# Causal attention: row-tiled transposes, two-chunk phases, and half of the row clips on ScalarE

**Profile.** One profiled execution on the slowest core, in us unless ns is written; L12 is line 12 of the kernel. 1 busy time (PEld: TensorE's weight loads), 2 busy tenths in 40 slices (PEclk: granted clock), 3 DMA queues, 4 the chain that ended last, 5 costly groups with the idle time before them and its releaser, 6 DMA issues. The chain is left out here.

```text
span 3846.4 us, 91300 instructions
## 1 busy us (share of the span) xinstructions
PE 3742.8 (97%) x36049; PEld 2621.6 (68%) x36049; DVE 2786.6 (72%) x5593; ACT 1637.7 (43%) x3138; POOL 843.2 (22%) x1486
## 2 busy tenths in 40 slices
PE   7999999999999999989999999999999999999999
PEld 3555555555555555568887788888888888788887
DVE  4444444444444444189999999999999999999996
ACT  3222222222222222046555555555555556555554
POOL 1333333333333333311111111111111111111110
PEclk9999999999999999989999999999999999999999
DMA  3111110111101110232222222223222223222221
GB/s 103 33 33 33 33 33 27 33 33 33 33 27 33 33 33 21 56 107 66 66 67 63 63 60 79 78 75 97 59 72 78 72 74 93 59 73 79 78 75 39
DMA packets 111180, 221.30 MB, mean 58 GB/s; under 512 B 8160, under 2 KB 85472, under 8 KB 102624
## 3 DMA queue, kind: packets, MB, share of 16 engines
q1 hardware_dynamic: 110816, 216.19, 19.2%
HBM read 165.70 MB, written 50.47 MB: 56 GB/s over the span
## 5 line engine op out<-in xcount | busy, mean ns | idle before, releaser
L802 ACT ACTIVATE probs<-ps_attn 128x512 f32<-128x512 f32 x2176 | 1183.8, 599 | 891.0 <-PE ps_attn L941 880.6
L941 PE MATMUL ps_attn<-ident,rows 128*128 128x128 f32 x8704 | 1165.1, 275 | 0.5
L941 PEld LDWEIGHTS ps_attn<-ident,rows 128*128 128x128 f32 x8704 | 986.6, 141 | 174.1 <-issue 59.4
L872 DVE TENSOR_SCALAR rows<-rows,row_max 128x1664 f32<-128x1664 f32 (+15 forms) x1024 | 801.4, 783 | 0.0
L795 POOL TENSOR_SCALAR_AFFINE_SELECT rows<-rows 128x128 f32<-128x128 f32 x1024 | 299.9, 293 | 1838.0 <-DVE rows L872 1838.0
L441 DVE TENSOR_TENSOR act<-ps,silu_w 128x512 f32<-128x512 f32 x256 | 175.2, 689 | 641.8 <-POOL silu_w L238 641.8
L953 PE MATMUL ps_attn<-probs,vx 128*32 128x128 f32 x17408 | 596.0, 274 | 0.0
L238 POOL TENSOR_TENSOR silu_w<-silu,weightT 128x512 f32<-128x512 f32 x256 | 338.5, 1322 | 1068.0 <-ACT silu L312 1067.2
L953 PEld LDWEIGHTS ps_attn<-probs,vx 128*32 128x32 f32 x17408 | 467.4, 110 | 116.6 <-issue 70.0
L863 DVE CUSTOM_DVE_ANT_0 rows<-ps_attn,early 128x1024 f32<-128x1024 f32 (+7 forms) x512 | 504.7, 986 | 29.9 <-PE ps_attn L927 24.1
L863 DVE CUSTOM_DVE_ANT_0 rows<-ps_attn,factor 128x1024 f32<-128x1024 f32 (+7 forms) x512 | 504.4, 985 | 17.4 <-PE ps_attn L927 12.0
(11 more groups left out here) (105 smaller groups left out, 2981.0 us busy)
## 6 DMA issues: line engine op xcount, KB each, us to landing
early<-table SPq DMA_DIRECT2D x32, 1024.0 KB, 19.2
factor<-table SPq DMA_DIRECT2D x32, 1024.0 KB, 19.2
q_parts<-early SPq DMA_DIRECT2D x96, 128.0 KB
k_parts<-early SPq DMA_DIRECT2D x96, 128.0 KB
early<-q_parts SPq DMA_DIRECT2D x32, 384.0 KB
early<-k_parts SPq DMA_DIRECT2D x64, 192.0 KB
qx<-q_parts SPq DMA_DIRECT2D x32, 384.0 KB
kx<-k_parts SPq DMA_DIRECT2D x64, 192.0 KB
```

The source lines that it names most:

```text
L802: nc.scalar.activation(dst, src, func, scale=scale).then_inc(t_read, 1)
L872: nc.vector.tensor_scalar(row, row, 0.0, top[:, s % NTOP:s % NTOP + 1], ALU.max, ALU.subtract).then_inc(row_done, 1)
L941: last = nc.tensor.transpose(bank_of("chunk", c)[:, at:at + P], rows[q][:, r, k * P:(k + 1) * P], ident[:])
```

**Old kernel.**

| what | value |
|---|---|
| median of three runs | 3848.01 us (3847.85 to 3848.57) |
| the profiled execution's own time | 3848.17 us |
| span of its profile | 3846.4 us |
| TensorE matmul busy | 3742.8 us, 97% |
| TensorE weight load busy | 2621.6 us, 68% |
| VectorE busy | 2786.6 us, 72% |
| ScalarE busy | 1637.7 us, 43% |
| GpSimd busy | 843.2 us, 22% |
| mean granted TensorE clock | 0.996 |

**Computes.**

```python
scores = relu(einsum('bhqd,bhkd->bhqk', q, k)) * R_hat[None]   # 4 x 16 heads, 2048 x 2048, head size 16
scores = where(causal, -inf, scores)
attn = softmax(scores / sqrt(hd), axis=-1)
ctx = einsum('bhqk,bhkd->bhqd', attn, v)
out = x + ctx @ Wo + bo + ffn(xn)
```

**Change tried.** Five things are changed at once, all in the attention.

- A 128 x 128 transpose becomes two of 64 rows, each with a 64 x 64 corner of the identity. The upper halves of a pair of chunks go to one PSUM bank and the lower halves to another, so that a bank holds 64 columns of each of eight blocks. ScalarE's exponent reads one such bank, again 128 x 512, and two of them make up a pair of chunks.
- A phase on TensorE's queue is one pair of chunks: its transposes, then scores and the value products of the pair before (`BATCH` 8 to 2).
- All scores are computed in four column strips of 32; before, those outside the batches of value products used the full width of 128.
- The tiles of groups `q` = 0 and 1, with 128 to 1,024 keys, are no longer clipped on VectorE. ScalarE does it in two passes over the row in SBUF, a Relu and an Identity with minus the maximum as its bias, after fixed chunks. VectorE's operation remains for groups 2 and 3. Each group needs one more small ScalarE operation for the negated maxima.
- A tile of more than 1,024 keys is divided into two slots at about its middle, and the scores are paced by an estimate of VectorE's work (`pace`) against the value products done.

```diff
-                        slots += [(len(tiles), k, min(SLOT, (t + 1) * P - k)) for k in range(0, (t + 1) * P, SLOT)]
+                        first = (t + 2) // 2 * P if (t + 1) * P > SLOT else (t + 1) * P
+                        slots += [(len(tiles), 0, first)] + [(len(tiles), first, (t + 1) * P - first)] * (first <= t * P)
...
+        ACT_QUADS = (0, 1)
+        by_act = [n for n, (u, q, r) in enumerate(tiles) if q in ACT_QUADS]
...
+            relu_at, less_at = ((-5, -3, -1, 1), (3, 5, 7, 9)) if q == 0 else ((11, 13, 15, 17), (19, 21, 23, 23))
...
+            second = SECOND_WORK + (k0 + kn) // 2 if ends_tile(s) and n not in clipped_at else 0
+            pace.append(pace[-1] + SLOT_WORK + kn + second)
...
-        BATCH, LAG_P, LAG_E, LAG_F = 8, 2, 1, 4
-        LEAD, T_SHARE = 84, 0.625
+        BATCH, LAG_P, LAG_E, LAG_F = 2, 2, 0, 4
+        LEAD = 0.68 * pace[-1] / NU
...
-            while made < NS and (key_blocks[made] <= progress + LEAD or c == NC - 1) and (made < 2 or row_free(made - 2) <= c):
+            while made < NS and (pace[made] <= progress * pace[-1] / NC + LEAD or c == NC - 1) and (made < 2 or row_free(made - 2) <= c):
...
-            ring.append(("chunk", c))
+            if c % 2:
+                ring += [("half", (c // 2, h)) for h in range(2)]
...
-            def exponent(c):
-                if c >= NPROB:
-                    act_e.wait_ge(pv_done, c - NPROB + 1)
-                read("chunk", c, probs[c % NPROB][:], bank_of("chunk", c), ACT.Exp, SM_SCALE)
+            def exponent(j, h):
+                if j >= NPAIR:
+                    act_e.wait_ge(pv_done, 2 * (j - NPAIR) + 2)
+                read("half", (j, h), probs[j % NPAIR][:, h, :], bank_of("half", (j, h)), ACT.Exp, SM_SCALE)
...
+                nc.scalar.activation(row, row, ACT.Relu).then_inc(relu_done, 1)
...
+                nc.scalar.activation(row, row, ACT.Identity, bias=less_top[:, i // QUAD % 2, r:r + 1]).then_inc(clipped, 1)
...
-                w = P // strips
...
-                    for a in range(0, P, w):
+                    for a in range(0, P, QW):
...
+            def transposed(j):
+                for c in (2 * j, 2 * j + 1):
+                    wait_for_rows(c)
+                for h in range(2):
+                    wait_for_bank(pe, "half", (j, h))
+                last = {}
+                for c in (2 * j, 2 * j + 1):
+                    u, half, blocks = chunks[c]
+                    for q, r, k in blocks:
+                        at = (QUAD * (c % 2) + strip(q, r)) * HALF
+                        for h, own in enumerate((slice(0, HALF), slice(HALF, P))):
+                            last[h] = nc.tensor.transpose(bank_of("half", (j, h))[:, at:at + HALF], rows[q][own, r, k * P:(k + 1) * P], ident[own, own])
...
-                transposed(c)
-                for s in slots_after[c]:
-                    scores(s)
+                if c % 2:
+                    transposed(c // 2)
                 for k in batch_after.get(c, ()):
+                    for s in slots_between[k]:
+                        scores(s)
                     output(k)
-                    for s in slots_between.get(k, ()):
-                        scores(s, strips=QUAD)
```

More of the change, by code:

```diff
@@ L570 @@
 NTB = 3
-NPROB = 12
+NPAIR = 6
+HALF = P // 2
 NTOP = 32
+SLOT_WORK = 75
+SECOND_WORK = 126
 def attention(nc, q_parts, k_parts, v_dram, y_dram, table, wo, ident, unit0, out):
@@ L591, in attention @@
         top = sb("row_max", [P, NTOP])
-        unused = sb("unused", [P, NTOP])
-        probs = [sb(f"probs{i}", [P, CHUNK]) for i in range(NPROB)]
+        less_top = sb("less_top", [P, 2, QUAD])
+        probs = [sb(f"probs{i}", [P, 2, CHUNK]) for i in range(NPAIR)]
         o_parts = [sb(f"o_parts{i}", [P, NQ, P]) for i in range(2)]
@@ L613, in attention @@
         t_psum, t_read = sem("t_psum"), sem("t_read")
+        negated, relu_done, clipped = sem("negated"), sem("relu_done"), sem("clipped")
         pv_done, o_done = sem("pv_done"), sem("o_done")
@@ L641, in attention @@
         ends_tile = lambda s: s + 1 == NS or slots[s + 1][0] != slots[s][0]
-        key_blocks = [0]
-        for n, k0, kn in slots:
-            key_blocks.append(key_blocks[-1] + kn // P)
+        ACT_QUADS = (0, 1)
+        by_act = [n for n, (u, q, r) in enumerate(tiles) if q in ACT_QUADS]
+        clipped_at = {n: i + 1 for i, n in enumerate(by_act)}
+        row_done_at = {n: i + 1 for i, n in enumerate(n for n in range(len(tiles)) if n not in clipped_at)}
+        slot_of = {n: s for s, (n, k0, kn) in enumerate(slots)}
+        relu_after, less_after = {}, {}
+        for n in by_act:
+            u, q, r = tiles[n]
+            relu_at, less_at = ((-5, -3, -1, 1), (3, 5, 7, 9)) if q == 0 else ((11, 13, 15, 17), (19, 21, 23, 23))
+            relu_after.setdefault(max(first_chunk[u] + relu_at[r], 1), []).append(n)
+            less_after.setdefault(first_chunk[u] + less_at[r], []).append(n)
+        pace = [0]
+        for s, (n, k0, kn) in enumerate(slots):
+            second = SECOND_WORK + (k0 + kn) // 2 if ends_tile(s) and n not in clipped_at else 0
+            pace.append(pace[-1] + SLOT_WORK + kn + second)
         def row_free(s):
@@ L657, in attention @@
         output_at = {k: c for c, ks in batch_after.items() for k in ks}
+        boundary = lambda c: min(x for x in batch_after if x >= min(c, NC - 1))
         evac_after, fold_after, ctx_after, proj_after = {}, {}, {}, {}
@@ L661, in attention @@
                 c = output_at[last_of_half[u, half]]
-                evac_after.setdefault(min(c + LAG_E, NC - 1), []).append((u, half))
-            fold_after.setdefault(min(c + LAG_F, NC - 1), []).append(u)
+                evac_after.setdefault(min((c + LAG_E) | 1, NC - 1), []).append((u, half))
+            fold_after.setdefault(boundary(c + LAG_F), []).append(u)
         evacs_before = {c: sum(output_at[last_of_half[u, half]] < c for u in range(NU) for half in range(2)) for c in batch_after}
@@ L668, in attention @@
                 for d in range(DT):
-                    ctx_after.setdefault(min(c + 3 + 8 * d, NC - 1), []).append((b, g, d))
+                    ctx_after.setdefault(boundary(c + 3 + 8 * d), []).append((b, g, d))
                 for half in range(2):
-                    proj_after.setdefault(min(c + 19 + 8 * half, NC - 1), []).append((b, g, half))
+                    proj_after.setdefault(boundary(c + 19 + 8 * half), []).append((b, g, half))
         made, made_at = 0, {}
@@ L676, in next_slots @@
             first = made
-            while made < NS and (key_blocks[made] <= progress + LEAD or c == NC - 1) and (made < 2 or row_free(made - 2) <= c):
+            while made < NS and (pace[made] <= progress * pace[-1] / NC + LEAD or c == NC - 1) and (made < 2 or row_free(made - 2) <= c):
                 made += 1
             return range(first, made)
-        slots_first, slots_after, slots_between = next_slots(-1, 0), {}, {}
+        slots_first, slots_between = next_slots(-1, 0), {}
         outputs = 0
         for c in range(NC):
-            slots_after[c] = next_slots(c, QUAD * (T_SHARE * (c + 1) + (1 - T_SHARE) * outputs))
             for k in batch_after.get(c, ()):
+                slots_between[k] = next_slots(c, outputs)
                 outputs += 1
-                if k % 2 and k != batch_after[c][-1]:
-                    slots_between[k] = next_slots(c, QUAD * (T_SHARE * (c + 1) + (1 - T_SHARE) * outputs))
             made_at[c] = made
@@ L793, in _ @@
                 diag = rows[q][:, r, t * P:(t + 1) * P]
-                pool.wait_ge(row_done, n + 1)
+                if n in clipped_at:
+                    pool.wait_ge(clipped, clipped_at[n])
+                else:
+                    pool.wait_ge(row_done, row_done_at[n])
                 nc.gpsimd.affine_select(out=diag, in_=diag, compare_op=ALU.is_ge, fill=MASKED, base=0,
@@ L802, in read, with negate, relu, less_max @@
                 nc.scalar.activation(dst, src, func, scale=scale).then_inc(t_read, 1)
-            def exponent(c):
-                if c >= NPROB:
-                    act_e.wait_ge(pv_done, c - NPROB + 1)
-                read("chunk", c, probs[c % NPROB][:], bank_of("chunk", c), ACT.Exp, SM_SCALE)
+            def exponent(j, h):
+                if j >= NPAIR:
+                    act_e.wait_ge(pv_done, 2 * (j - NPAIR) + 2)
+                read("half", (j, h), probs[j % NPAIR][:, h, :], bank_of("half", (j, h)), ACT.Exp, SM_SCALE)
+            def negate(n):
+                s = slot_of[n] - QUAD + 1
+                act_e.wait_ge(scaled, s + QUAD)
+                nc.scalar.activation(less_top[:, (clipped_at[n] - 1) // QUAD % 2, :], top[:, s % NTOP:s % NTOP + QUAD], ACT.Copy, scale=-1.0).then_inc(negated, 1)
+            def relu(n):
+                u, q, r = tiles[n]
+                row = rows[q][:, r, 0:(QUAD * q + r + 1) * P]
+                act_e.wait_ge(scaled, slot_of[n] + 1)
```

(54 more changed lines are left out.)

**Effect.** The kernel now needs 1.9% more time.

| kernel | median, us | ratio to before (95% interval) |
|---|---|---|
| before | 3847.93 (3846.45 to 3848.57) | 1 |
| changed | 3922.77 (3919.11 to 3925.25) | 1.0194 (1.0177 to 1.0212) |

The changed kernel is slower by 75 us, 1.2 us for each of the 64 heads. The first transpose starts at 1,665 us in one trace and at 1,666 us in the other, so all of the loss lies in the attention.

The account below looks back on a forecast made before the run. The prediction took ScalarE, at 29 us a head, as narrowly the new limit, with TensorE about 27 and VectorE 28. Imperfect overlap gave 31 us a head: 64 x 2 us = 123 us saved, 3,725 us, range 3,660 to 3,845.

Parts of the forecast that it names:

- the overlap: Attention: three engines with 27 to 29 us of work a head, coupled by three banks and two score buffers, take 31 us.
- TensorE's own work: Attention: TensorE's 32 us a head become about 27, from cheaper transposes less added shape changes.
- VectorE's relief: Attention: VectorE loses the clip of eight of a head's sixteen tiles, 4.1 us a head; 32.2 us become 28.
- ScalarE's load: Attention: ScalarE gains 16 passes a head, 9,216 elements, 9.5 us; 19.5 us become 29, narrowly the new limit.
- The transposes: TensorE, attention: two row halves in separate PSUM banks run side by side, at half of 14.8 us a head: minus 7.4.
- changes of shape: TensorE, attention: they rise from about 8 to 34 a head; at an estimated 0.1 us each, 2.6 us given back.
- The sum: Attention: 31 us a head for the three coupled engines, 64 x 2 us = 123 us saved, 3,725 us.
- The rival that was named: TensorE's row halves run one after the other, each paying its weight load: 34.5 us a head, 3,940 us; slower 0.17.

Follow-up runs that it names:

- run 85: No run's label: "run" is a verb here; with every clip counted the scores run 85 key blocks ahead on average, against 81.

**Why the prediction was wrong.**

The forecast was 3,725 us, a gain of 123 us; the kernel took 3,922.77 us, 75 us more than before. The step that failed first is the overlap: three engines with 27 to 29 us of work a head were to fit into 31 us, and the sum had no term for the order in which TensorE issues the scores, which the change also altered. Of the miss of 198 us, 94 are this order. The other 104 us remain with the order put right; TensorE's own work, forecast too small, is the part of them that the traces show best.

**The main cause of the loss is the order of the scores.** The change paces them by an estimate of VectorE's work and gives a tile whose clip moved to ScalarE no clip time. With a clip counted for every tile, and no other line changed, the kernel took 3,829.11 us against 3,922.77: 94 us, more than the whole loss. What the pace does is seen in TensorE's waits for a score buffer between 1760 and 3700 us: 92.6 us with the pace of the change, 20.2 with every clip counted. The pace packs the tiles without a VectorE clip close together. A head has 17 phases on TensorE's queue, each one pair of chunks: its transposes, then scores and value products. In a head in the middle of the run the changed kernel's schedule gives the neighbouring phases 5 and 6 scores of 13 and 15 key blocks; with every clip counted no two neighbouring phases hold more than 23 blocks together. In the packed phases TensorE's queue stands in front of two full score buffers, so the next transposes come late, and ScalarE sits idle for want of them: in one such stretch of the trace TensorE stood for 0.70 us and ScalarE then for 1.12 us. Timed from exponent to exponent in the two traces, mean of 60 heads:

| phases of a head | pace of the change, us | every clip counted, us |
|---|---|---|
| 0 to 2 | 6.46 | 5.94 |
| 5 and 6 | 4.84 | 3.80 |
| 14 to 16 | 5.80 | 5.91 |
| all 17 | 34.79 | 33.38 |

The other nine phases together differ by less than 0.1 us, so nearly all of the 1.41 us a head (64 x 1.41 = 90 us) lies in the two packed phases and in the first three, which hold 27 key blocks in the changed kernel and 23 with every clip counted. The last three hold 19 against 28, and that gives back only 0.1 us.

**VectorE's relief: right in size, worth nothing here.** The forecast took 4.1 us a head off VectorE; its clips fell by 250 us in all, 3.9 us a head. But with every clip counted in the pace, the kernel took 3,829.11 us with these clips on ScalarE and 3,828.34 with them on VectorE. The relief was paid for by ScalarE: with its passes cut to 8 columns, in that same order, the kernel took 3,780.62 us, 48 us less.

**ScalarE's load: right in the total, partly by luck.** 9.5 us a head were forecast; its busy time rose by 615 us, 9.6 a head. But the two passes' own rows are 753 us, 11.8 a head. One pass over 1,024 columns of SBUF took 1.08 us (Relu) and 1.21 us (Identity with a bias), where the forecast's 0.86 ns an element and 0.1 us of start give 0.98. The total came out since the records of ScalarE's neighbouring operations overlap, by 372 us in all against 176 before, which the forecast did not consider.

**The transposes: the mechanism was right, the terms were mis-sized.** The forecast said that the row halves would run side by side, and that TensorE would fall from 32 to 27 us a head: 7.4 us off for the halves, 2.6 back for changes of shape at an estimated 0.1 us. The halves start 33 ns apart, 65 ns a block against 109 before, where half would have been 54. The forecast gives no row for its 0.1 us, and the changes cost more: after the start of the last half transpose it takes 154 ns until the next operation starts, and after the start of the last value product 203 ns until the next transpose does. The Trainium skill, TensorEngine Tiling (Array Packing), Key Properties, says that changing the tiling mode drains the engine. The trace fits that, with these 154 and 203 ns. Counted from each start to the next between 1760 and 3700 us, without idle time, the transposes fell from 15.6 to 11.0 us a head and the value products rose from 8.0 to 10.4. In all TensorE's busy time fell by 119 us, 1.9 us a head and not 5.

**The sum: "three engines between 27 and 29 us" and 2 us lost to coupling.** TensorE remained at about 31 us a head (89% of 34.79). Even with both other engines' clips cut to 8 columns the kernel took 3,760.75 us, so in this order 3,725 us was out of reach whatever the other two did. The coupling too costs more than 2 us: between 1760 and 3700 us TensorE was idle for 215 us, 3.9 us a head, and with every clip counted for 152 us, 2.6 us a head. Relief of ScalarE alone brought 57 us, of VectorE alone 81, of both 162. (The forecast's 64 x 2 us is 128 and not 123, and a head took 33.8 us before, not 33; neither matters here.)

**The rival that was named did not happen.** The forecast's way to a loss was that the halves run one after the other. The halves start 33 ns apart, so that a block takes 65 ns where a whole transpose took 109. With whole transposes in the changed kernel it took 4,107.72 us, 185 us more; the halves help.

**What the rest of the change is worth** is the row-tiled transposes, the two-chunk phases, the strips and the balanced slots together: with all clips on VectorE 3,828.34 us, 20 us less than before. VectorE is then 98% busy, which leaves little room for TensorE's relief. The parts were not tried one by one, but for the halves.

That the pace's count makes the 94 us is shown by the run. That it does so by packing slots into neighbouring phases is read from the phases' times, the waits and one stretch, and was not tried by itself: the same line also lets the scores run 85 key blocks ahead on average in place of 81, and no run holds that lead fixed.

**What to carry to other kernels.**

When work moves from one engine to another, look for every place where the schedule counts that work: a pace or a lead computed from it moves the order of other engines too, and that can cost more than the move. Run the move with the order held fixed before judging either. Where one queue feeds two consumers in a fixed order, here scores for VectorE and transposes for ScalarE, look for bursts: the traces here suggest that a burst for one is a gap for the other.

**What the runs showed of the hardware that was not expected.**

Changes of the shape of TensorE's array cost more than was assumed: 203 ns from the start of the last value product to that of the next transpose, in the kernel before and in the changed one alike, where 0.1 us was allowed. The changed kernel has 34 changes a head where there were about 8, and the value products' part of TensorE's time rose by 2.4 us a head, over half of the 4.5 us that the transposes gained.

The kernels with row halves have 51,200 matmuls in place of 36,049, and TensorE then sits idle at times with no releaser that the trace shows ("issue"), up to 2.6 us at once and 25 us in all between 1760 and 3700 us of the changed kernel, and 65 us with both clips cut. The kernel before has none in its matmuls, and with whole transposes in the changed kernel (42,496 matmuls) there were 0.2 us. The instruction queue moved 6.28 MB against 4.24:

```profile
q8 instruction: 383, 6.28, 0.7%
```

Late instructions would explain it. The Trainium skill, Runtime: NRT & Kernel Launch, Instruction fetch mechanics, says that the cost of going from one block of instructions to the next is mostly hidden. The traces show the gaps where the load is largest, and in the changed kernel each "issue" gap of over 1.5 us is followed, 1.2 to 1.8 us after its end, by a 16 KB packet of the instruction queue. But with both clips cut some gaps have a packet inside them, and no run here changes the load alone, so the cause is left open.
